# Score matmuls of the first self-attention on 24-row key parts with the scale folded in, and a deeper pipeline

### Which function is being tuned?

```python
def _fq(x, delta, zp, n_bits):
    xi = _round_ste(x / delta) + zp
    xq = jnp.clip(xi, 0.0, 2.0 ** n_bits - 1.0)
    return (xq - zp) * delta

def _attn(x, ctx, wq, wk, wv, wo, bo, dq, dk, dv, dw):
    ...
    sim = jnp.einsum('bhid,bhjd->bhij', _fq(q, dq, 128.0, 8), _fq(k, dk, 128.0, 8)) * SCALE
    attn = jax.nn.softmax(sim, axis=-1)
    out = jnp.einsum('bhij,bhjd->bhid', _fq(attn, dw, 0.0, 8), _fq(v, dv, 128.0, 8))
    out = out.transpose(0, 2, 1, 3).reshape(b, n, D)
    return out @ wo + bo
...
h1 = _ln(x, ln1_g, ln1_b)
x = _attn(h1, h1, a1_wq, a1_wk, a1_wv, a1_wo, a1_bo, d_q1, d_k1, d_v1, d_w1) + x
# then cross-attention, a gated feed-forward, and layer 1
```

### What was edited?

Keys are multiplied by the attention scale once, in float32, and split into three bf16 parts (`kparts`) whose sum is the scaled key. The three parts of one head stand in 24 rows of a 32-row group, the query's 8 rows stand there three times, and a score matmul contracts over these 24 rows in place of 128 masked ones. The tiles for the first four heads are placed by matmuls with `place_q` and `place_k`; the rest goes to DRAM and comes back by 24 transfers for each batch element. The exponential then takes the negated maximum as its bias; the scaling of the reciprocals moves from GpSimd to ScalarE; `pexp` holds heads i and i + 1; transposes and value matmuls run one unit later. Side work moves to other units.

```diff
         qi = sb("qi", [P, B * N], BF16)
-        ki = sb("ki", [P, B * N], BF16)
         vi = sb("vi", [P, B * NB * P], BF16)
         q_st = sb("q_st", [ROWS, B * H * N], BF16)
         k_st = sb("k_st", [P, B * H * N], BF16)
+        q4, k4 = (k_st[:, w * B * G4 * N:(w + 1) * B * G4 * N].rearrange("p (b t n) -> p b t n", b=B, t=G4)
+                  for w in range(2))
+        kparts = k_st[:, 2 * B * G4 * N:2 * B * G4 * N + B * PARTS * N].rearrange("p (b t n) -> p b t n", b=B, t=PARTS)
+        place_q = sb("place_q", [32, P], BF16)
+        place_k = sb("place_k", [32, P + PARTS * DH], BF16)
         arena = sb("arena", [P, 2 * GH * HW])
-        pexp = arena[:, 0:4 * N].rearrange("p (j q n) -> p j q n", j=2, q=2)
...
@@ -286,7 +293,20 @@
             sp.dma_start(w1[:], ins["L1_xattn_W1"]).then_inc(ld["l1b"], 16)
             sp.dma_start(w2[:], ins["L1_xattn_W2"].rearrange("(c p) n -> p c n", p=P)).then_inc(ld["l1b"], 16)
 
-
+            for b in range(B):
+                first = 1 - b
+                sp.wait_ge(q_int, [2, 5][b])
+                sp.dma_start(scr_i[b, 0], qi[:, feat(b)]).then_inc(i_scr[b], 16)
+                sp.wait_ge(i_lo, b + 1)
+                sp.dma_start(scr_i[b, 1:].rearrange("t p n -> p t n"), kparts[:, b]).then_inc(i_scr[b], 16)
+                sp.wait_ge(i_scr[b], 32)
+                for g in range(G4):
+                    for p in range(PARTS):
+                        at = 32 * g + DH * p
+                        for dst, src in ((q4, 0), (k4, 1 + p)):
+                            sp.dma_start(dst[at:at + DH, b, first:, :],
+                                         scr_i[b, src].rearrange("(t g d) n -> g d t n", t=G4, g=G4)[g, :, first:, :])\
+                                .then_inc(i_stk[b], 16)
 
 
             for b in range(B):
...
 
+            pool.memset(place_q[:], 0.0).then_inc(i_place, 1)
+            pool.memset(place_k[:], 0.0).then_inc(i_place, 1)
+            pool.wait_ge(i_place, 2)
+            pool.wait_ge(k_ident, 4)
+            corner = ident[0:32, 0:32].rearrange("r (g d) -> r g d", g=G4)
+            for p in range(PARTS):
+                pool.tensor_copy(place_q[:].rearrange("r (g c) -> r g c", g=G4)[:, :, DH * p:DH * p + DH], corner)\
+                    .then_inc(i_place, 1)
+            pool.tensor_copy(place_k[:, PARTS * DH:].rearrange("r (g c) -> r g c", g=G4)[:, :, 0:DH], corner)\
+                .then_inc(i_place, 1)
+
...
                 u = 2 * i + j
-                pool.wait_ge(a_rec, u + 1)
-                if not (isinstance(i, int) and i < 1):
-                    pool.wait_ge(a_quant, u - 1)
-                pool.nop(nofuse=True)
...
                 for q in range(2):
-                    w = pool.tensor_scalar(p16[:, r, j, q, :], pexp[:, j, q, :], prec[:, j, q:q + 1], H16,
+                    w = pool.tensor_scalar(p16[:, r, j, q, :], pexp[:, r, j, q, :], prec[:, j, q:q + 1], H16,
...
@@ -469,13 +495,20 @@
             nc.scalar.activation(ident16[:], ident[:], ACT.Copy).then_inc(k_ids, 1)
             nc.scalar.activation(identb[:], ident[:], ACT.Copy).then_inc(k_ids, 1)
             norm_out(0)
-            integers(1, qi[:, feat(0)])
-            integers(2, ki[:, feat(0)])
-            act.wait_ge(k_head, 3)
-            act.wait_ge(q_int, 2)
-            for h in range(2):
-                nc.scalar.activation(k_st[:, h * N:(h + 1) * N], ki[:, feat(0)], ACT.Copy,
-                                     scale=headmask[:, h:h + 1]).then_inc(a_mask, 1)
+
+            def key_part(n, b):
+                if n == 0:
+                    act.wait_ge(q_int, 3 * b + 1)
+                    nc.scalar.activation(kparts[:, b, 0, :], kscaled, ACT.Copy).then_inc(i_hi, 1)
+                else:
+                    act.wait_ge(i_r, b + 1)
+                    nc.scalar.activation(kparts[:, b, 1, :], kscaled, ACT.Copy).then_inc(i_mid, 1)
+
+            key_part(0, 0)
+            integers(2, qi[:, feat(0)])
+            key_part(1, 0)
+            act.wait_ge(i_ps, 1)
+            nc.scalar.activation(q4[:, 0, 0, :], ps[:, 4, :], ACT.Copy).then_inc(i_q0, 1)
             integers(3, vi[:, feat(0)])
...
-            def exps(i, j):
+            def scaled(i, j):
+
+                u = 2 * i + j
+                act.wait_ge(a_rec, u + 1)
+                if not (isinstance(i, int) and i < 1):
+                    act.wait_ge(a_quant, u - 1)
+                nc.scalar.activation(prec[:, j, :], rsum[:, j, :], ACT.Copy, scale=rscal[:, 3:4]).then_inc(a_scaled, 1)
+
+            def exps(i, r, j):
                 u = 2 * i + j
                 act.wait_ge(a_max, u + 1)
-                nc.scalar.activation(nbias[:, j, :], nmax[:, j, :], ACT.Copy, scale=lgs[:, 0:1]).then_inc(a_bias, 1)
-                act.wait_ge(a_bias, u + 1)
+                if not (isinstance(i, int) and i < 2):
+                    act.wait_ge(a_quant, u - 3)
+                for q in range(2):
+                    nc.scalar.activation(pexp[:, r, j, q, :], ps[:, 2 * j + q, :], ACT.Exp, bias=nmax[:, j, q:q + 1],
+                                         accum_out=psums[:, j, q:q + 1]).then_inc(a_exp, 1)
+
+            def exp_head(i, r):
+                exps(i, r, 0)
                 if not (isinstance(i, int) and i == 0):
-                    act.wait_ge(a_quant, u - 1)
-                for q in range(2):
-                    nc.scalar.activation(pexp[:, j, q, :], ps[:, 2 * j + q, :], ACT.Exp,
-                                         bias=nbias[:, j, q:q + 1], scale=lgs[:, 0:1],
-                                         accum_out=psums[:, j, q:q + 1]).then_inc(a_exp, 1)
+                    scaled(i - 1, 1)
+                exps(i, r, 1)
+                scaled(i, 0)
 
             def exp_scores(first, last):
-                with act.Fori(first, last) as i:
-                    for j in range(2):
-                        exps(i, j)
-
-            for i in range(15):
-                for j in range(2):
-                    exps(i, j)
+                with act.Fori(first, last) as k:
+                    for r in range(2):
+                        exp_head(2 * k + r, r)
+
+            for i in range(H):
...
                     norm_out(1)
                 if i == 4:
-                    integers(4, qi[:, feat(1)])
+                    key_part(0, 1)
                 if i == 6:
-                    integers(5, ki[:, feat(1)])
-                if i == 8:
+                    key_part(1, 1)
+                if i == 7:
+                    integers(5, qi[:, feat(1)])
+                if i == 9:
                     integers(6, vi[:, feat(1)])
-                if i == 9:
...
-            exp_scores(15, 20)
+            exp_scores(8, 11)
             out_T(0)
-            exp_scores(20, 26)
+            exp_scores(11, 14)
             norm_out(2)
-            exp_scores(26, 28)
+            exp_scores(14, 15)
             integers(9, qi[:, feat(0)])
-            exp_scores(28, B * H)
+            exp_scores(15, 16)
+            scaled(B * H - 1, 1)
...
@@ -747,8 +794,8 @@
             mm(ps[:, 6, 0:8], ones_row[:], scal_row[:], start=True, stop=True).then_inc(cols_ps, 1)
             pe.wait_ge(ld["w_a1"], 48)
             pe.wait_ge(ln_out, 1)
-            project(0, 1, wsq["L0_xattn_a1_wq"][:]).then_inc(proj_done, 1)
-            project(0, 2, wsq["L0_xattn_a1_wk"][:]).then_inc(proj_done, 1)
+            project(0, 1, wsq["L0_xattn_a1_wk"][:]).then_inc(proj_done, 1)
+            project(0, 2, wsq["L0_xattn_a1_wq"][:]).then_inc(proj_done, 1)
...
                 i, j = u // 2, u % 2
-                b = i // H
-                if i < 2:
-                    pe.wait_ge(a_mask, i + 1)
-                elif i < H:
-                    pe.wait_ge(a_mask_hi, i - 1)
-                else:
-                    pe.wait_ge(a_mask1, i - H + 1)
+                b, h = i // H, i % H
+                t, g = h // G4, h % G4
+                if u == 2 * G4:
+                    pe.wait_ge(i_stk[0], 2 * 16 * G4 * PARTS)
+                elif u == 2 * H:
+                    pe.wait_ge(i_stk[1], 2 * 16 * G4 * PARTS)
+                rows = slice(32 * g, 32 * g + PARTS * DH)
                 for q in range(2):
                     if u >= 2:
                         pe.wait_ge(a_exp, 2 * u + q - 3)
-                    at = b * N + (2 * j + q) * P
-                    mm(ps[:, 2 * j + q, :], qi[:, at:at + P], k_st[:, i * N:(i + 1) * N],
+                    at = (2 * j + q) * P
+                    mm(ps[:, 2 * j + q, :], q4[rows, b, t, at:at + P], k4[rows, b, t, :],
                        start=True, stop=True).then_inc(a_scores, 1)
...
+            pe.wait_ge(i_place, 6)
             pe.wait_ge(q_int, 2)
+            pe.wait_ge(consts_dve, 1)
+            mm(ps[:, 4, :], place_q[:], qi[0:32, feat(0)], start=True, stop=True).then_inc(i_ps, 1)
+            pe.wait_ge(i_lo, 1)
+            for p in range(PARTS):
```

(218 more changed lines are left out.)

### What did one profiled run look like?

How to read it: one execution, slowest core, us unless ns; L and a number is a source line. 1 busy time by engine, 2 the same in 40 slices (tenths; PEclk the granted TensorE clock), 3 DMA queues, 4 the chain that set the end, 5 groups by cost and what they waited for, 6 DMA issues and landing times.

```text
span 494.7 us, 9602 instructions
## 1 busy us (share of the span) xinstructions
PE 367.5 (74%) x3298; PEld 230.0 (46%) x3325; DVE 336.0 (68%) x678; ACT 261.3 (53%) x557; POOL 147.1 (30%) x235
## 2 busy tenths in 40 slices
PE   3787876777768762454688668977998996898686
PEld 2354544445445441333645434544554543565554
DVE  5799899988989969889644636987650307366330
ACT  2788777787668933244232320013667784477422
POOL 2277666787666752314311000000000000000000
PEclk9799889999889985655679977999999999599999
DMA  3500000000000000000000387400000000000001
GB/s 98 164 3 2 1 1 1 2 1 2 0 1 1 1 1 0 1 1 0 1 1 1 115 176 185 85 9 1 1 0 9 1 2 1 0 3 2 0 1 42
DMA packets 8986, 11.40 MB, mean 23 GB/s; under 512 B 732, under 2 KB 8398, under 8 KB 8654
## 3 DMA queue, kind: packets, MB, share of 16 engines
q1 hardware_dynamic: 8932, 10.87, 8.6%
q10 hardware_dynamic: 16, 0.00, 0.0%
HBM read 8.05 MB, written 2.72 MB: 22 GB/s over the span
## 4 chain that ended last, share of the span: by engine, by line
PE 34%; DVE 21%; issue 18%; ACT 12%; POOL 7%; DMA 5%; DVEq 1%; POOLq 1%; SPq 0%; ACTq 0%
ACT arena L502 6%; PE ps L972 4%; PE ps L1008 3%; DVE nmax L1261 3%; POOL share L368 3%; PE ps L993 3%; DMA k_st<-scr_k 3%; DVE xmax L1355 3%; PE ps L1025 2%; PE ps L1092 2%; PE ps L712 2%; PE ps L937 2%; DVE xhat L1202 2%; DVE nm L1466 1%; PE ps L738 1%
## 5 line engine op out<-in xcount | busy, mean ns | idle before, releaser
L502 ACT ACTIVATE arena<-ps,nbias,lgs 128x512 f32<-128x512 f32 x128 | 98.4, 772 | 10.3 <-POOL share L368 7.1
L368 POOL TENSOR_SCALAR share<-arena,prec 128x512 f16<-128x512 f32 x128 | 91.6, 716 | 19.6 <-POOL prec L362 14.7
L350 POOL TENSOR_TENSOR rstd<-vareps,neghalf 128x4 f32<-128x4 f32 x12 | 12.2, 1013 | 237.0 <-DVE vareps L1195 237.0
L1261 DVE TENSOR_REDUCE nmax<-ps 128x2 f32<-128x1024 f32 x64 | 77.7, 1215 | 5.2 <-PE ps L804 4.5
L1466 DVE TENSOR_REDUCE nm<-ps 128x128 f32 (+3 forms) x128 | 54.0, 481 | 16.2 <-PE ps L974 15.9
L804 PE MATMUL ps<-k_st,qi 128*128 128x512 bf16 x109 | 42.1, 407 | 25.5 <-ACT arena L502 22.6
L817 PEld LDWEIGHTS ps<-ident,share 128*128 128x128 f16 x512 | 35.1, 102 | 23.5 <-POOL share L368 10.9
L1274 DVE TENSOR_SCALAR share<-ps 128x1024 bf16<-128x1024 f16 x64 | 43.7, 683 | 2.5 <-PE ps L817 1.9
L817 PE MATMUL ps<-ident,share 128*128 128x128 f16 x512 | 41.4, 227 | 4.4 <-POOL share L368 4.3
L972 PE MATMUL ps<-k_st,q_st 72*128 72x128 bf16 (+3 forms) x128 | 33.9, 314 | 8.5 <-DMA k_st<-scr_k 4.0
L812 PE MATMUL ps<-ki 128*128 128x512 bf16 x125 | 39.6, 398 | 0.2
(11 more groups left out here) (169 smaller groups left out, 741.9 us busy)
## 6 DMA issues: line engine op xcount, KB each, us to landing
q_st<-scr_q SPq DMA_DIRECT2D x6, 384.0 KB
k_st<-scr_k SPq DMA_DIRECT2D x6, 384.0 KB
x<-in_x SPq DMA_DIRECT2D x2, 256.0 KB, 3.0
ffw<-in_L_xattn_ff_w SPq DMA_DIRECT2D x1, 512.0 KB, 4.3
w<-in_L_xattn_W SPq DMA_DIRECT2D x2, 256.0 KB, 4.6
out_x<-x SPq DMA_DIRECT2D x2, 256.0 KB, 2.3
scr_q<-share SPq DMA_DIRECT2D x1, 384.0 KB, 2.6
scr_k<-share SPq DMA_DIRECT2D x1, 384.0 KB, 3.0
```

The lines of the kernel that those rows point to most:

```text
L368: w = pool.tensor_scalar(p16[:, r, j, q, :], pexp[:, j, q, :], prec[:, j, q:q + 1], H16, ALU.mult, ALU.add)
L502: nc.scalar.activation(pexp[:, j, q, :], ps[:, 2 * j + q, :], ACT.Exp, bias=nbias[:, j, q:q + 1], scale=lgs[:, 0:1], accum_out=psums[:, j, ...
L1261: nc.vector.tensor_reduce(nmax[:, j, :], ps[:, 2 * j:2 * j + 2, :], AX.X, ALU.max, negate=True)\
```

### How fast was the old version?

| what | value |
|---|---|
| time, median of 3 runs (lowest to highest) | 499.15 us (497.15 to 505.14) |
| profiled execution: its time, its span | 496.52 us, 494.7 us |
| busy share of the span: PE, DVE, ACT, POOL | 74%, 68%, 53%, 30% |
| busy in 16.03 to 180.25 us (164.22 us): PE, DVE, ACT, POOL | 123.79, 143.90, 126.20, 114.17 us |
| granted TensorE clock, 16.03 to 180.25 us | 0.94 |
| granted TensorE clock, 160 to 180 us; 180 to 200 us | 1.00; 0.54 |

### What happened to the run time?

Run time went up by 6.3%.

The kernel after takes 530.10 us (median of 4 runs, 528.44 to 531.67), the kernel before 499.22 us on the same chip: a ratio of 1.063, 95% interval 1.058 to 1.069. It is 6% slower. Ratios are taken over fast runs alone and can differ in the third digit from the quotient of the medians. The profiled execution took 530.47 us with a span of 528.7 us, beside 496.52 and 494.7 us before.

The account below looks back on a forecast made before the run. ScalarE was to bind the first self-attention: 64 x 2.0 = 128 us plus some 8 us of copies and half-hidden VectorE side work, put at 148 instead of 164 us. Sum: 499.15 - 16 + 4 = 487 us, range 474 to 498.

Parts of the forecast that it names:

- a unit: One of 64 pieces of layer 0's first self-attention, two per head and batch; 2.57 us on average before, 2.07 us late.
- ScalarE binds at 2.0 us a unit: First self-attention: two exponentials and one small operation, 1.84 us, about 2.0 with gaps, make ScalarE the limit.
- The forecast stage: Layer 0's first self-attention, first score matmul to last evacuation, put at 148 us instead of 164.
- The strongest way to slower: 24-row score matmuls halve TensorE's clock; units some 3 us for a third of them, about 508 us; slower: 0.08.
- Its example of a low clock: TensorE's granted clock falling to half after 180 us, cited for what 24-row score matmuls might cause.
- 128 us of units: First self-attention: 64 units at ScalarE's 2.0 us each.
- 8 us of ScalarE's copies: First self-attention: some 8 us of ScalarE copies added to its 128 us of units.
- half of VectorE's 16 us: First self-attention: about 16 us of VectorE side work kept, half hidden by exponential buffers and one more unit of depth.
- The start: Before the first score: splitting the keys in three parts and placing them, a chain over two engines, some 4 us more.
- side work no longer waited for: First self-attention: VectorE work between row maxima, such as key masks (at most 11.7 us); 32 us were lost there.

### Why was the prediction wrong?

The main cause: a score matmul on 24 rows instead of 128 leaves TensorE's granted clock at half through most of the first self-attention (mean 0.58 instead of 0.94), and at half clock TensorE's own work makes a unit 2.97 us long, where VectorE, the next engine, needs some 1.8 us. Shown from both sides: the kernel before with its score matmuls cut to 32 rows, and nothing else, went from 498.72 to 543.92 us; the kernel after with its score matmuls put back to 128 rows went from 530.10 to 482.79 us, beside 500.01 us for the kernel before.

- *The step that failed: ScalarE binds at 2.0 us a unit, and TensorE stands nowhere in the sum.* TensorE's work was taken as it was, at full clock, though the change altered the shape of its matmuls. The forecast stage was 148 us; it took 195.27 us, and the 47 us between them are more than the whole miss (530.1 instead of 487).
- *The strongest way to slower was the right mechanism, with too little weight.* It said that matmuls on 24 rows may let the clock fall and that a unit would then take some 3 us: 2.97 us was measured. It allowed this for a third of the units and 508 us, and gave slower a chance of 0.08. The clock's mean of 0.58 between levels of 0.50 and 1.00 means that it was at the lower one for about 84% of the stage (1.00 - 0.84 x 0.50 = 0.58).
- *Its example of a low clock was of another kind.* It pointed to the stretch after 180 us, where TensorE has little to do (busy for 6.90 of 20 us from 180 to 200 us, clock 0.54); in the changed stage TensorE is busy. The kernel before ran at 1.00 with TensorE busy for 13.54 of 20 us (100 to 120 us); with 32-row scores in the same stretch it was busy for 20.00 of 20 us and stayed at 0.50. Being busy did not bring the clock back, and two 128-row fillers in each unit did not hold it. The Trainium skill, "TensorE: Matmul & The Clock Gate", section "Part 1: The HAM clock gate", says that the clock follows how busy the engine has been recently; by that rule the stage, in which TensorE was busy for 182.32 of 195.27 us, would have run at full clock. This case's traces disagree, and they decide.
- *A score matmul on few rows was no shorter.* At half clock a pair of 24-row scores took 1.03 us and a pair of 128-row fillers 1.03 us. The Trainium skill, on the same page, section "Why this matters for your kernels", says that a single matmul on 32 rows takes the time of one on 128; the trace agrees (1.03 us for a pair of 32-row scores too). There was never time to win by the smaller contraction itself.
- *Without the fall of the clock the forecast time was near, in part by luck.* With 128-row scores the change takes 482.79 us, ratio 0.966, beside a forecast of 487 us, and its stage 142.79 us beside 148 us. But ScalarE did not bind: its exponential became shorter, 682 instead of 773 ns, and VectorE set the unit, 1.79 us at its shortest. Sixty-four units of 1.79 us are 115 us, where 128 us were forecast; what is above that is 28 us, where 20 us were. The two errors offset each other. The forecast's own terms, 128 us of units, 8 us of ScalarE's copies and half of VectorE's 16 us, make 144 us and not 148; the other 4 us have no term. The start cost 2.5 us, not 4 us (18.51 instead of 16.03 us).
- *The forecast gain came from the other place.* The unit was to gain little (2.07 to 2.0 us, 64 x 0.07 = 4.5 us) and most was to come from side work no longer waited for. With 128-row scores the stage is 22.1 us shorter than in the kernel before (142.79 instead of 164.91 us); units of 1.79 instead of 2.07 us would give up to 64 x 0.28 = 18 us of that, an estimate, and leave some 4 us for side work. How much of either comes from the masks, the deeper pipeline or the larger buffer was not taken apart.
- *What stays open.* Why rows matter for the clock is not shown, only that it falls with them: 0.94, 0.83 and 0.54 in the stage with 128, 64 and 32 rows in the kernel before (64 rows in a single run).

### What carries over to other kernels?

Before cutting a matmul's contraction to fewer rows, count what TensorE's work in that stage costs at half clock and compare it with the time of a unit so far: here 2.97 us against 2.07 us. If the rows are masked or zero anyway, the full-height matmul cost no more time here and kept the clock: in the kernel before only 8 of the 128 key rows of a score matmul held numbers, and the stage ran at 0.94. Fillers are no cure by themselves: here, with the clock at half, they were 0.85 us of every unit, and without them the same kernel took 489.26 us (a single run) instead of 530.10 us. Whether they earn their place beside 128-row scores was not tried.

### What did the runs show of the hardware?

- TensorE's granted clock went with the rows of the score matmuls (0.94, 0.83 and 0.54 with 128, 64 and 32 rows) and not with busy time (0.50 while busy for 20.00 of 20 us).
- The heights differ most in how the clock came back. It fell behind a pause of TensorE with either: after 1.56 us in the kernel after, after 1.98 us in the same kernel with 128-row scores (without the fillers it also fell with no pause above 0.2 us just before, at 58 and 164 us). With 128 rows it was at full again from 130 us; with 24 rows it stayed at half from 100 to 153 us, with TensorE busy for 50.99 of 53 us, until eight side matmuls on 128 rows came. Rows of the timeline, and busy time by stretch, first in the kernel after, then with 128-row scores:

```profile
97.64 0.36 PE L876 MATMUL ps<-vi,share 128*128 128x8 bf16 x8 [1.56 <-DVE share L1342]
...
100.00:153.00 53.00, 50.99 (x338) 28.42 (x344) 35.42 (x55) 29.31 (x93) 27.83 (x41) 0.50 0.00 1
...
153.26 1.69 PE L785 MATMUL ps<-w_L_xattn_a_wo,xhat 128*128 128x128 f32 x8
...
156.58 0.60 PE L851 MATMUL ps<-k_st 24*128 24x512 bf16 x2
...
158.28 0.60 PE L851 MATMUL ps<-k_st 24*128 24x512 bf16 x2
```

```profile
126.53 0.38 PE L880 MATMUL ps<-vi,share 128*128 128x8 bf16 x8 [1.98 <-DVE share L1347]
...
130.00:132.00 2.00, 2.00 (x23) 1.23 (x22) 2.00 (x4) 1.42 (x6) 1.74 (x4) 1.00 0.00 0
```

  Behind the side matmuls the same unit with its 24-row scores takes 1.70 us (156.58 to 158.28) instead of 2.97 us. All four rises of the clock inside the stage of the kernel after came where TensorE had full-height work with no 24-row scores between: side matmuls that start at 33.94, 87.62 and 153.26 us, and the fillers and transposes behind the last score, at 209 us.
- An exponential of 128 x 512 took 773 ns with both scale and bias read from a tile and 682 ns with the bias alone, 91 ns less, at half clock as at full clock (683 ns with 128-row scores). The Trainium skill, "ScalarE: Activation LUTs", section "What ACT_TABLE_LOAD costs", gives about 93 ns for each such operand; the trace agrees.
- GpSimd's 3.52 us of setting to zero held up VectorE's normalisation, four operations of 128 x 128 that start 0.14 us earlier and share no data with it. In the kernel after with 128-row scores, whose tiles are first set to zero, and, below it, the same four in the kernel after itself:

```profile
9.89 4.31 DVE L1263 TENSOR_SCALAR xhat<-x,mv,rstd 128x128 f32<-128x128 f32 x4 [0.37 <-POOL rstd L383]
10.03 3.52 POOL L403 MEMSET k_st<- 128x4096 f32 x1
```

```profile
9.92 1.11 DVE L1259 TENSOR_SCALAR xhat<-x,mv,rstd 128x128 f32<-128x128 f32 x4 [0.38 <-POOL rstd L381]
```

4.31 us instead of 1.11 us. The Trainium skill, "SBUF — State Buffer", section "Who interferes with whom", says that VectorE and GpSimd share one port pair as an exclusive lock; the trace agrees, with four operations that took 3.20 us longer beside a setting to zero of 3.52 us.
